# One sum and one low part of the moving operand on GpSimd, a new order of the first products, and down weights loaded before the adapter blocks

## What was changed

Five things. (1) The sum for product 7 is made by GpSimd (`x_sum`) and no longer by VectorE, and the low part of product 3's operand too (`split_x` on GpSimd); ScalarE rounds operand 3 right behind operand 5. (2) In the first pair of each stage the order of products is 1, 2, 5, then product 1 of pair 1, 6, product 2 of pair 1, 7, 4, 3. (3) ScalarE and VectorE prepare the weight four products ahead before the next moving operand, and no longer behind it. (4) GpSimd does its first sums ahead of the adapter gather in half 0, and ahead of its output stores in OUT. (5) At the start of DOWN the queue issues the first two `w_down` loads before it waits for the stored activations and loads the adapter blocks `a_down`.

```diff
     for p in range(PAIRS[stage]):
         at.append(("P", p, 5))
+        if p == 0:
+            at += [("P", 1, 1), ("P", 0, 6), ("P", 1, 2), ("P", 0, 7), ("L", 0, 11), ("L", 0, 22), ("P", 0, 4), ("L", 0, 21),
+                   ("P", 0, 3), ("L", 0, 12)]
+            continue
...
+PREPARE = {1: 6, 2: 7, 5: 4}
+V_HIGHS = {1: 0, 2: 4, 5: 8, 3: 10, 6: 12, 7: 14, 4: 16}
...
+            def x_sum(half, st):            # GpSimd; half and stage
+                for i in range(2):
+                    for k in range(2 * i, 2 * i + 2):
+                        if st == GATE:
+                            pool.wait_ge(x_in[1][KH + k], 16 * (half + 1))
+                        else:
+                            pool.wait_ge(evicted, ITEMS * half + ITEMS - KT + KH + k + 1)
+                    pool.wait_ge(t_ready, TS * (2 * half + st) + i + 1)
+                    b12, b22 = (xr[:, KH * row + 2 * i:KH * row + 2 * i + 2, CH:NT] for row in range(2))
+                    nc.gpsimd.tensor_tensor(b12, b22, b12, ALU.subtract).then_inc(t3_ready, 1)
+            def split_x(half, st):          # GpSimd
+                for i in range(2):
+                    pool.wait_ge(v_hi, VHS * (2 * half + st) + V_HIGHS[3] + i + 1)
+                    at = (slice(None), REGION[3], slice(2 * i, 2 * i + 2), slice(None))
+                    nc.gpsimd.tensor_tensor(xv[LO][at], x_block(3, 2 * i, 2), xv[HI][at].bitcast(F32), ALU.subtract
+                                            ).then_inc(v3_ready, 1)
...
+            x_sum(0, GATE)
+            split_x(0, GATE)
             pool.wait_ge(adapters_in, 16)
-            pool.wait_ge(x_in[1][KH - 1], 16)
             gather_lb(0)
...
+                x_sum(half, OUT)
+                split_x(half, OUT)
                 for q in range(1, PAIRS[OUT]):     # the output stores
...
+                if half + 1 < HALVES:              # behind them
+                    x_sum(half + 1, GATE)
+                    split_x(half + 1, GATE)
...
+                    for t in range(2):             # the queue, group g of DOWN
+                        load(half, first + 2 + t, w_down[2 * g + t])
                     if g == 0:
                         for c in range(CHUNKS):
                             sp.wait_ge(act_stored[0][c], act_stores(half, PAIRS[GATE] - 2))
                         for s in range(SEQ_HALF):
                             sp.dma_start(ad_raw[:, s, :, :]..., one(a_down, of[s])).then_inc(ad_in, 16)
-                    for t in range(2):
-                        load(half, first + 2 + t, w_down[2 * g + t])
...
-                        if p == 0 and j in (1, 2, 5, 6):          # ScalarE; VectorE likewise
-                            round_xs(half, GATE, {1: 6, 2: 7, 5: 4, 6: 3}[j])
+                        round_next(half, GATE, STEP[GATE][(p, j)])
+                        if p == 0 and j in PREPARE:
+                            round_xs(half, GATE, PREPARE[j])
...
-                        round_next(half, GATE, STEP[GATE][(p, j)])
...
                 round_xs(half, OUT, 5)
+                round_xs(half, OUT, 3)
```

More of the change, by code:

```diff
@@ L117 @@
 LBS = PAIRS[GATE] + PAIRS[OUT] - 1
-V_PIECES = {1: 0, 2: 4, 5: 8, 6: 10, 7: 12, 4: 14, 3: 16}
-VS = 18
-TS = 8
+PREPARE = {1: 6, 2: 7, 5: 4}
+V_HIGHS = {1: 0, 2: 4, 5: 8, 3: 10, 6: 12, 7: 14, 4: 16}
+V_PIECES = {1: 0, 2: 4, 5: 8, 6: 10, 7: 12, 4: 14}
+VHS = 18
+VS = 16
+TS = 6
 GROUP_SPLITS = GROUP_TILES * GROUPS + CHUNKS
@@ L291, in cond_resid_kernel @@
         t_ready = sem("t_ready")
+        t3_ready = sem("t3_ready")
+        v3_ready = sem("v3_ready")
         v_hi = sem("v_hi")
@@ L551, in _ @@
                 sp.wait_ge(v_ready, VS * (2 * half + 2))
+                sp.wait_ge(v3_ready, 2 * (2 * half + 2))
                 sp.dma_start(b_exp_raw, b_exp).then_inc(b_exp_in, 16)
@@ L608, in product @@
                     if p == 0 and k % (KH // pieces) == 0:
-                        pe.wait_ge(v_ready, VS * (2 * half + st) + V_PIECES[j] + k * pieces // KH + 1)
+                        if j == 3:
+                            pe.wait_ge(v3_ready, 2 * (2 * half + st) + k * pieces // KH + 1)
+                        else:
+                            pe.wait_ge(v_ready, VS * (2 * half + st) + V_PIECES[j] + k * pieces // KH + 1)
                     for w, a in PASSES:
@@ L829, in round_x @@
                 else:
-                    sc.wait_ge(t_ready, TS * (2 * half + st) + {5: 0, 6: 2, 7: 4, 4: 6}[j] + i + 1)
+                    if j == 7:
+                        sc.wait_ge(t3_ready, 2 * (2 * half + st) + i + 1)
+                    else:
+                        sc.wait_ge(t_ready, TS * (2 * half + st) + {5: 0, 6: 2, 4: 4}[j] + i + 1)
                 copy(xv[HI][:, REGION[j], n * i:n * (i + 1), :], x_block(j, n * i, n)).then_inc(v_hi, 1)
@@ L898, in mask_ranks @@
                 sc.wait_ge(v_ready, VS * (2 * half + 1))
+                sc.wait_ge(v3_ready, 2 * (2 * half + 1))
                 for c in range(CHUNKS):
@@ L962, in _ @@
                     round_xs(0, GATE, 5)
+                    round_xs(0, GATE, 3)
                 if n >= 2:
@@ L1038, in _ @@
                             keep(half, OUT, p, j)
-                        if p == 0 and j in (1, 2, 5, 6):
-                            round_xs(half, OUT, {1: 6, 2: 7, 5: 4, 6: 3}[j])
+                        round_next(half, OUT, STEP[OUT][(p, j)])
+                        if p == 0 and j in PREPARE:
+                            round_xs(half, OUT, PREPARE[j])
                         if (p, j) == (1, 7):
@@ L1044, in _ @@
                             round_expert(half, p)
-                        round_next(half, OUT, STEP[OUT][(p, j)])
                         if p == PAIRS[OUT] - 1 and half + 1 < HALVES:
@@ L1059, in _ @@
                                 round_w(half + 1, GATE, *first[3])
+                                round_xs(half + 1, GATE, 3)
                     elif kind == "LOGITS":
@@ L1137, in split_x @@
                 n = 1 if j in (1, 2) else 2
-                dve.wait_ge(v_hi, VS * (2 * half + st) + V_PIECES[j] + i + 1)
+                dve.wait_ge(v_hi, VHS * (2 * half + st) + V_HIGHS[j] + i + 1)
                 at = (slice(None), REGION[j], slice(n * i, n * (i + 1)), slice(None))
@@ L1151, in block_of @@
                     return xr[:, KH * row + 2 * i:KH * row + 2 * i + 2, col * CH:(col + 1) * CH]
-                read = {5: ((0, 0), (0, 1)), 6: ((1, 1),), 7: (), 4: ((1, 0),)}[j]
+                read = {5: ((0, 0), (0, 1)), 6: ((1, 1),), 4: ((1, 0),)}[j]
                 for row, col in read:
@@ L1169, in x_sum @@
                     dve.wait_ge(v_ready, before + V_PIECES[5] + i + 1)
-                    dve.wait_ge(t_ready, done + 0)
+                    dve.wait_ge(t_ready, done)
                     less(block_of(0, 0), block_of(1, 1), block_of(0, 0)).then_inc(t_ready, 1)
-                elif j == 7:
-                    less(block_of(0, 1), block_of(1, 1), block_of(0, 1)).then_inc(t_ready, 1)
                 else:
@@ L1183, in prepare @@
             def prepare(half, st, j):
-                of = {1: 6, 2: 7, 5: 4, 6: 3}[j]
-                if of != 3:
+                of = PREPARE[j]
+                if of != 7:
                     x_sums(half, st, of)
@@ L1403, in _ @@
                                 act1(half, p - 1)
-                        if p == 0 and j in (1, 2, 5, 6):
+                        split_next(half, GATE, STEP[GATE][(p, j)])
+                        if p == 0 and j in PREPARE:
                             prepare(half, GATE, j)
@@ L1418, in _ @@
                             split_group(half, 0, 1)
-                        split_next(half, GATE, STEP[GATE][(p, j)])
                     elif kind == "TAIL":
@@ L1473, in _ @@
                             take_v(half, OUT, p)
-                        if p == 0 and j in (1, 2, 5, 6):
+                        split_next(half, OUT, STEP[OUT][(p, j)])
+                        if p == 0 and j in PREPARE:
                             prepare(half, OUT, j)
@@ L1479, in _ @@
                             split_expert(half, p)
-                        split_next(half, OUT, STEP[OUT][(p, j)])
                         if p == PAIRS[OUT] - 1 and half + 1 < HALVES:
```

## The program it belongs to

```python
# x: 8 sequences x 256 tokens x 1024; one adapter and one language number per sequence
gate = x @ W_gate.T + 0.5 * (x @ A_gate[a].T) @ B_gate[a].T      # 2752 wide, rank 16
up   = x @ W_up.T   + 0.5 * (x @ A_up[a].T)   @ B_up[a].T
act  = silu(gate) * up
x    = x + act @ W_down.T + 0.5 * (act @ A_down[a].T) @ B_down[a].T
base   = x @ W.T                                                  # 1024 x 1024
gates  = top-2 softmax of (x @ Wr.T + 5 * onehot(language))       # 8 experts
x      = x + base + 2 * sum_e gates[e] * (x @ A[e].T) @ B[e].T    # rank 16
```

## Where the time went without the edit

| what | value |
|---|---|
| time, median of 3 (lowest to highest) | 1723.66 us (1723.11 to 1723.77) |
| profiled execution: time, span | 1725.49 us, 1723.8 us |
| TensorE matmul (PE) busy | 1645.0 us, 95% |
| VectorE (DVE) busy | 1099.7 us, 64% |
| ScalarE (ACT) busy | 582.8 us, 34% |
| GpSimd (POOL) busy | 96.2 us, 6% |
| mean granted TensorE clock | 0.985 |
| TensorE waits on ScalarE's copies `xb` (L770) | 29.2 us in 11, longest 6.3 |
| TensorE waits on VectorE's `xv_lo`, GATE and OUT (L612) | 20.6 us in 5, longest 14.7 (the very first matmul) |

### One profiled run, no edit

How to read it: one execution, slowest core, us unless ns; L and a number is a source line. 1 busy time by engine, 2 the same in 40 slices (tenths; PEclk the granted TensorE clock), 3 DMA queues, 4 the chain that set the end, 5 groups by cost and what they waited for, 6 DMA issues and landing times.

```text
span 1723.8 us, 19283 instructions
## 1 busy us (share of the span) xinstructions
PE 1645.0 (95%) x7124; PEld 1342.3 (78%) x7124; DVE 1099.7 (64%) x1526; ACT 582.8 (34%) x957; POOL 96.2 (6%) x148
## 2 busy tenths in 40 slices
PE   4999999999989999989989999999998999999896
PEld 3878888888768888758867888888886888887685
DVE  6755555555556666886586555555555666678852
ACT  4543333333321111243355333333333111113531
POOL 3001000000000000000100000000000000000011
PEclk9999999999999999999999999999999999999998
DMA  5226222222342322225532252322224323223143
GB/s 187 71 89 228 98 83 89 83 83 89 100 147 86 96 87 86 80 99 170 105 84 87 83 180 92 107 85 87 85 87 148 96 86 91 93 86 135 43 98 49
DMA packets 63455, 174.78 MB, mean 101 GB/s; under 512 B 9058, under 2 KB 19554, under 8 KB 63362
## 3 DMA queue, kind: packets, MB, share of 16 engines
q1 hardware_dynamic: 48512, 131.23, 23.7%
q0 software_dynamic: 12544, 33.93, 7.5%
q10 hardware_dynamic: 2306, 8.39, 1.2%
HBM read 134.19 MB, written 42.21 MB: 102 GB/s over the span
## 4 chain that ended last, share of the span: by engine, by line
PE 75%; issue 14%; DVE 5%; DMA 2%; POOL 1%; ACT 1%; SPq 1%; DVEq 0%; POOLq 0%; ACTq 0%
PE chain L612 26%; PE cd L612 10%; PE bc L612 10%; PE cd L728 6%; PE bc L728 6%; PE ex L728 6%; PE chain L728 6%; DVE xv_lo L1086 1%; POOL out L405 1%; PE bc L626 1%; PE cd L626 1%; DVE xr L1092 1%; DMA stage<-w_down 1%; PE bc L694 1%; DVE wv_lo L1086 1%
## 5 line engine op out<-in xcount | busy, mean ns | idle before, releaser
L612 PE MATMUL chain<-xv_hi,wv_hi 128*128 128x512 f32 x864 | 343.8, 398 | 49.8 <-ACT xb L770 29.2
L612 PE MATMUL chain<-xv_lo,wv_hi 128*128 128x512 f32 x864 | 340.9, 395 | 0.0
L612 PE MATMUL chain<-xv_hi,wv_lo 128*128 128x512 f32 x864 | 340.4, 394 | 0.0
L1086 DVE TENSOR_TENSOR wv_lo<-stage,wv_hi 128x512 fp32r<-128x512 f32 x216 | 148.9, 690 | 154.3 <-ACT wv_hi L770 153.0
L612 PEld LDWEIGHTS chain<-xv_hi,wv_hi 128*128 128x128 f32 x864 | 164.9, 191 | 91.0 <-ACT xb L770 34.5
L1086 DVE TENSOR_TENSOR wv_lo<-sums,wv_hi 128x512 fp32r<-128x512 f32 x162 | 112.1, 692 | 154.4 <-ACT wv_hi L770 154.1
L770 ACT ACTIVATE xv_hi<-stage 128x1024 fp32r<-128x1024 f32 x88 | 88.7, 1049 | 348.8 <-PE cd L694 80.8
L770 ACT ACTIVATE wv_hi<-stage 128x512 fp32r<-128x512 f32 x216 | 134.8, 625 | 204.4 <-PE cd L612 109.7
L612 PEld LDWEIGHTS chain<-xv_hi,wv_lo 128*128 128x128 f32 x864 | 164.6, 191 | 35.0
L612 PEld LDWEIGHTS chain<-xv_lo,wv_hi 128*128 128x128 f32 x864 | 165.0, 191 | 34.0
L770 ACT ACTIVATE xb<-chain 128x512 f32<-128x512 f32 x172 | 102.5, 596 | 236.9 <-PE chain L612 231.2
(11 more groups left out here) (153 smaller groups left out, 2540.3 us busy)
## 6 DMA issues: line engine op xcount, KB each, us to landing
stage<-w_gu SPq DMA_DIRECT2D x86, 512.0 KB, 4.7
stage<-w_down SPq DMA_DIRECT2D x44, 512.0 KB, 3.6
act_dram<-xb POOLq DMA_DIRECT2D x84, 256.0 KB, 2.3
stage<-act_dram SPq DMA_DIRECT2D x42, 512.0 KB, 3.6
xb<-lb_dram SPq DMA_DIRECT2D x132, 64.0 KB, 4.3
xr<-x_t SPq DMA_DIRECT2D x32, 256.0 KB, 5.7
xr<-x_t SPq DMA_DIRECT2D x16, 512.0 KB, 10.3
stage<-w_out SPq DMA_DIRECT2D x16, 512.0 KB, 4.5
```

What stands on the lines that cost most here:

```text
L612: mm = nc.tensor.matmul(out_bank, wv[w][:, n % WRING, k * P:(k + 1) * P], x_operand(j, a, k), start=opens and first, stop=last, skip_group ...
L1086: return nc.vector.tensor_tensor(dst, whole, high.bitcast(F32), ALU.subtract)
```

## Measured

The edit hardly moved the run time (+0.32%).

The kernel takes 1729.98 us (median of 7, 1727.5 to 1732.52) against 1723.74 us before in the same runs: a ratio of 1.0032, 95% interval 1.0023 to 1.0041. The forecast was 1716 us and faster. The time lies at the very edge of the range, on the other side of no change.

What follows compares the result with a forecast made beforehand. TensorE was taken as busy nearly throughout, so only its waits at the two DOWN starts and four openings could change. 1723.7 - 15 (DOWN) + 8 (openings) gave about 1716 us, range 1704 to 1730.

Steps and rivals of the forecast that it cites:

- The loads at the start of DOWN: At both starts of DOWN, early down weights remove two waits (11.1 us) and 2 us of half clock after each: -15 us.
- The openings, if GpSimd cost VectorE nothing: In the four openings, VectorE's relief, less the work now ahead of product 7, gives about -1 us each, -4 in all.
- That the two engines exclude one another: In the openings, GpSimd and VectorE seem to block each other: eight 8-element GpSimd operations took 10.72 us beside busy VectorE.
- The cost of that: Four GpSimd pieces block VectorE 4.7 to 9.4 us per opening, partly in idle time; net +2 us each, +8 in all.
- The way to the other side: Full mutual blocking on product 7's path, +24 us over the openings, only -11 from DOWN: near 1737 us; slower given 0.22.
- The product of the next pair that fills the gap: In each opening, one product of 2.7 us fills part of TensorE's gap at product 7.

## Afterwards

### Why the prediction was wrong

**Main cause.** GpSimd's sixteen pieces (in each of the four openings, two of the sum for product 7 and two of operand 3's low part) hold VectorE up for 33 us, to relieve it of 19 us, and VectorE is what TensorE mostly waits for there. That is the larger part of what turns a gain of about 15 us elsewhere into a loss of 6 us. Two runs show it: with the pieces cut to a few columns and all else of the change kept, the kernel took 1705.55 us and not 1729.98 us; with the same pieces done in full by VectorE it took 1717.71 us.

**A second cause, smaller.** With the pieces back on VectorE the kernel was still slower than the kernel before with the early down weights alone (1707.87 us): by 10 us in the medians, and by 6.4 us in the traces from the first matmul on. VectorE does the same work in both, so this is the price of the new order of work: the weights prepared first, operand 3 rounded early, the products moved. Two waits at adapter products became longer by 1.3 us each, and product 4, now straight behind product 7, waits 0.69 us in each opening; which of the three parts costs how much stays open.

**The loads at the start of DOWN: right.** The forecast was -15 us, from two waits of 11.1 us in all and a stretch of about 4 us at half clock (granted 0.50) after each. With the early loads alone the kernel took 1707.87 us, a ratio of 0.9911, or about 15 us less (10 to 20 us by the interval, 16.9 us by the traces). The down weights had stood in the queue behind a wait for stored activations that they do not need.

**The openings, if GpSimd cost VectorE nothing: right in direction, the size not resolved.** The forecast was -1 us per opening, -4 in all: VectorE is relieved of two pairs of pieces, but most of that goes back, since weights now stand ahead of the sums, operand 3 is rounded before the copy that product 7 waits for, and product 4 follows product 7 directly. The runs show both parts. By the traces the new order costs 6.4 us, and leaving the 19 us of pieces out of VectorE gives 8.8 us. What is left is -2.4 us against the early loads alone, within the noise of these runs.

**That the two engines exclude one another: right.** It was read off eight tiny GpSimd operations that took 10.72 us beside a busy VectorE. After the change one VectorE subtraction of 0.69 us lasted 10.08 us, until the fourth GpSimd piece had ended. The Trainium skill, "SBUF — State Buffer", section "Who interferes with whom", says that a VectorE instruction with two SBUF inputs contends with a GpSimd instruction that reads SBUF, and that one with at most one SBUF input, outside the two-port modes, does not. The trace agrees on both: beside a GpSimd piece an add with one input in PSUM kept its 1.22 us, and the subtraction of two SBUF tiles behind it took 1.77 us for a usual 0.69 us.

**The cost of that: the step that failed.** The prediction put the blocking at 4.7 to 9.4 us per opening, "partly in its idle time", and took "+2 us per opening net, +8 in all". With the -4 above, that leaves 12 us for the blocking itself. The blocking came within its bound, at 7.6 to 9.4 us per opening. But it cost 24 us of kernel time (1705.55 to 1729.98 us; 25.8 us by the traces), and the openings lost 23.4 us net, 5.9 per opening, against the early loads alone. What was wrong is the idle time that should have taken up much of it. Before the change, VectorE has hardly any in an opening: in OUT, half 0, its operations followed each other with gaps of less than 0.1 us from 753.89 to 774.4 us, and in GATE, half 1, from 869.54 to 894.8 us. From the first of these stretches (VectorE, before):

```profile
753.89 2.35 DVE L1092 TENSOR_TENSOR xr<-xr 128x1024 f32<-128x1024 f32 x2
756.30 2.36 DVE L1086 TENSOR_TENSOR xv_lo<-xr,xv_hi 128x1024 fp32r<-128x1024 f32 x2
758.57 0.69 DVE L1086 TENSOR_TENSOR wv_lo<-stage,wv_hi 128x512 fp32r<-128x512 f32 x1
...
761.58 2.36 DVE L1086 TENSOR_TENSOR xv_lo<-xr,xv_hi 128x1024 fp32r<-128x1024 f32 x2
763.86 0.69 DVE L1086 TENSOR_TENSOR wv_lo<-stage,wv_hi 128x512 fp32r<-128x512 f32 x1
764.46 0.69 DVE L1092 TENSOR_TENSOR sums<-stage,sums 128x512 f32<-128x512 f32 x1
765.06 2.35 DVE L1092 TENSOR_TENSOR xr<-xr 128x1024 f32<-128x1024 f32 x2
767.47 2.36 DVE L1086 TENSOR_TENSOR xv_lo<-xr,xv_hi 128x1024 fp32r<-128x1024 f32 x2
```

So about three quarters of the 33 us of held time came out as kernel time. It shows at TensorE: against the early loads alone it idles 17 us more, and is busy 6 us longer with the same 7124 matmuls, at a mean granted clock of 0.984 and not 0.989.

**The way to the other side.** The prediction named it: engines that block each other fully on the path of product 7, at 6 us per opening, +24 us, with only -11 us from DOWN, near 1737 us. By the traces the openings came to +23.4 us and the loads to -16.9 us, and 1723.7 + 23.4 - 16.9 is the 1730 us measured. That the +24 was met is partly luck: 6.4 us of it is the new order of work and not blocking, and in the opening of OUT, half 0, the wait at product 7 became shorter, while TensorE waited longer at products 5 and 6.

**The product of the next pair that fills the gap: no help here.** The prediction counted one product of 2.7 us per opening into part of the gap. With the old order of products, and GpSimd's pieces as in the change, the kernel took 1728.52 us, no more than with the new order (1729.98 us). As long as VectorE delivers late, products moved forward only move the wait. In the opening of OUT, half 0, TensorE waits 8.51 us at products 5 and 6 and 0.80 us at product 7 with the old order, and 6.46 and 2.66 us with the new one.

### What to carry to other kernels

A two-input subtraction moved from VectorE to GpSimd still costs VectorE time while VectorE works on two inputs in SBUF: here sixteen pieces that VectorE does in 19 us took GpSimd 45.7 us and held VectorE up for 33 us. So look first whether VectorE has idle time in that stretch. Read the hold from the length of VectorE's instructions: they became longer, and no wait for GpSimd stood in the list of waits. A change of several parts hides its best one: here two moved lines in the load queue were worth about 15 us, and the other parts took it away. Look in the queue for loads that stand behind a wait that isn't theirs.

### What the runs showed of the hardware

- A GpSimd subtraction of 128x1024 took 2.40 us at the least (beside one VectorE add with an input in PSUM and a subtraction that waited) and up to 3.4 us; VectorE takes 1.22 us for the same. The Trainium skill, "GPSIMD Engine Reference", section "3. Performance versus the Vector engine", puts GpSimd's add of 2048 float32 elements at 1.96 times VectorE's time. The shortest piece here agrees, at 2.40 against 1.22 us; the others took longer.
- Who waits was not the same in each opening. In GATE, half 0, the two engines took turns; in GATE, half 1, four GpSimd pieces queued back to back ran for 9.65 us, and a VectorE instruction that had started 0.13 us after the first of them ended only 0.56 us after the last. What decides whether a waiting VectorE instruction gets its turn between two pieces was not tried.
